# Scores of a half from 32 matmuls over 64 rows instead of 64 over 32 rows, keys kept in four masked copies

### What does this kernel compute?

```
h = relu(tok(x))                                   # [128, 16, 256]
xn = layernorm(h)
q = (xn @ Wq + bq).reshape(B, S, 16, 16)
latent = xn @ Wl + bl                              # 64 wide
k = (latent @ Wk + bk).reshape(B, S, 16, 16)
v = (latent @ Wv + bv).reshape(B, S, 16, 16)
attn = softmax(einsum('bihd,bjhd->bhij', q, k) * 16 ** -0.5)
h = h + einsum('bhij,bjhd->bihd', attn, v).reshape(B, S, 256) @ Wo + bo
h = h + moe(layernorm(h))                          # top 4 of 16 experts, and the shared pair
```

### Which lines change?

The two parts of the scores become one. A matmul takes 64 rows (four heads) of the queries and streams 128 columns of keys, which lie in four copies, each masked to one of the four heads (`hmask`, made once from the masks of even and odd heads). That is 32 matmuls a half in eight array tiles of 64 by 32, where the upper 64 rows write bank b0 and the lower 64 rows bank b1, and no barrier is left in the step. `ke` writes four copies for each of the two halves of the model's width, eight activations where it had four. `pv` reads the attention in the new order of blocks. The order of all four engines is written anew, and the two tables that keep scatters and matmul bursts apart are changed: `sc.5` waits for three scatters instead of two, `pv.4` and `sc.7` for none, `pv.5` for five, and `s2.1` has no gate any more.

```diff
-PE_ORDER = """h0.0 h0.1 h0.2 tr1.0 h0.3 q.0 tr1.1 lat.0 tr1.2 lat.1 kv.0 tr1.3 q.1 sc.0 kv.1 q.2 lat.2 sc.1 lat.3 q.3 kv.2 kv.3 pv.0 sc.2 pv.1 wo.0 sc.3
-wo.1 h0.4 pv.2 h0.5 tr2.0 tr2.1 wo.2 tr1.4 lg.0 lat.4 lg.1 q.4 pv.3 tr2.2 tr1.5 kv.4 rank.1 lat.5 wo.3 q.5 h0.6 kv.5 lg.2 sc.4 h0.7 tr2.3
-tr1.6 lg.3 lat.6 sc.5 q.6 tr1.7 kv.6 lat.7 pv.4 sc.6 rank.3 q.7 kv.7 sc.7 pv.5 wo.4 wo.5 pv.6 tr2.4 wo.6 lg.4 pv.7 tr2.5 lg.5 wo.7 tr2.6
-lg.6 gu.0 rank.5 tr2.7 gu.1 lg.7 gu.2 sd.0 gu.3 rank.7 gu.4 gu.5 tab.7 gu.6 sd.1 gu.7 sd.2 sd.3"""
-ACT_ORDER = """relu.0 relu.1 xn1.0 relu.2 te1.0 xn1.1 relu.3 xn1.2 qe.0 te1.1 late.0 xn1.3 late.1 te1.2 ve.0 ke.0 te1.3 qe.1 sel.0 ve.1 ke.1 exp.0 late.2
-qe.2 sel.1 p32.0 late.3 qe.3 exp.1 ke.2 ve.2 p32.1 ve.3 ps.0 sel.2 ke.3 ps.1 exp.2 p32.2 sel.3 xn2.0 relu.4 ps.2 xn2.1 relu.5 exp.3 te2.0
-te2.1 xn1.4 p32.3 te1.4 lge.0 xn1.5 late.4 lge.1 xn2.2 qe.4 ps.3 te2.2 te1.5 ve.4 ke.4 late.5 qe.5 relu.6 ke.5 lge.2 xn2.3 ve.5 sel.4 xn1.6
-relu.7 te2.3 te1.6 exp.4 lge.3 late.6 xn1.7 p32.4 sel.5 qe.6 te1.7 ve.6 ke.6 exp.5 ps.4 late.7 sel.6 p32.5 qe.7 exp.6 ve.7 ke.7 p32.6 sel.7
-ps.5 exp.7 xn2.4 ps.6 p32.7 te2.4 lge.4 xn2.5 ps.7 te2.5 xn2.6 lge.5 te2.6 lge.6 xn2.7 si.0 te2.7 si.1 lge.7 si.2 si.3 si.4 si.5 si.6 si.7"""
-DVE_ORDER = """ln1.0 ln1.1 ln1.2 ln1.3 iota.0 smx.0 sum.0 brow.0 smx.1 T.0 sum.1 T.1 ps2.0 smx.2 ps2.1 sum.2 dn2.0 T.2 dn2.1 smx.3 ln1.4 ps2.2 sum.3 ln1.5
-dn2.2 T.3 rtA.1 rtB.1 ps2.3 sl.1 wj.1 dn2.3 ln1.6 smx.4 ln1.7 sum.4 rtA.3 T.4 smx.5 rtB.3 sum.5 sl.3 smx.6 wj.3 sum.6 T.5 ps2.4 T.6 smx.7
-ps2.5 dn2.4 sum.7 dn2.5 ps2.6 T.7 dn2.6 ps2.7 rtA.5 dn2.7 rtB.5 sl.5 gm.0 wj.5 gm.1 rtA.7 gm.2 rtB.7 sa.0 sl.7 gm.3 tb.7 gm.4 wj.7 tc.7 gm.5
+PE_ORDER = """h0.0 h0.1 h0.2 tr1.0 h0.3 lat.0 tr1.1 q.0 lat.1 tr1.2 kv.0 q.1 lat.2 q.2 sc.0 kv.1 tr1.3 kv.2 sc.1 lat.3 sc.2 q.3 pv.0 kv.3 pv.1 wo.0 sc.3
+wo.1 h0.4 pv.2 tr2.0 h0.5 lg.0 tr2.1 wo.2 lg.1 pv.3 h0.6 tr1.4 tr1.5 tr2.2 lat.4 wo.3 lg.2 q.4 rank.1 lat.5 kv.4 tr2.3 tr1.6 h0.7 q.5 lg.3
+sc.4 lat.6 q.6 tr1.7 kv.5 lat.7 kv.6 rank.3 sc.5 pv.4 sc.6 q.7 wo.4 kv.7 pv.5 sc.7 tr2.4 wo.5 lg.4 pv.6 wo.6 tr2.5 pv.7 lg.5 wo.7 tr2.6 lg.6
+gu.0 rank.5 tr2.7 gu.1 lg.7 gu.2 sd.0 gu.3 rank.7 gu.4 gu.5 tab.7 gu.6 sd.1 gu.7 sd.2 sd.3"""
+ACT_ORDER = """relu.0 relu.1 xn1.0 relu.2 te1.0 xn1.1 relu.3 late.0 xn1.2 te1.1 qe.0 late.1 xn1.3 te1.2 ve.0 ke.0 late.2 qe.1 qe.2 sel.0 ve.1 ke.1 exp.0
+ke.2 sel.1 te1.3 ve.2 p32.0 late.3 exp.1 sel.2 qe.3 p32.1 ps.0 exp.2 ke.3 ps.1 ve.3 p32.2 sel.3 xn2.0 relu.4 exp.3 ps.2 te2.0 xn2.1 relu.5
+lge.0 p32.3 te2.1 xn1.4 lge.1 xn1.5 ps.3 xn2.2 relu.6 te1.4 te1.5 te2.2 late.4 xn1.6 lge.2 qe.4 xn2.3 late.5 ve.4 ke.4 te2.3 relu.7 qe.5
+lge.3 te1.6 sel.4 late.6 xn1.7 qe.6 te1.7 ve.5 exp.4 late.7 ke.5 p32.4 ve.6 ke.6 sel.5 ps.4 sel.6 exp.5 qe.7 exp.6 ve.7 p32.5 ke.7 p32.6
+ps.5 xn2.4 sel.7 te2.4 exp.7 lge.4 ps.6 p32.7 xn2.5 te2.5 ps.7 xn2.6 lge.5 te2.6 lge.6 xn2.7 si.0 te2.7 si.1 lge.7 si.2 si.3 si.4 si.5 si.6
+si.7"""
+DVE_ORDER = """ln1.0 ln1.1 ln1.2 ln1.3 iota.0 smx.0 sum.0 brow.0 smx.1 T.0 sum.1 smx.2 T.1 ps2.0 sum.2 ps2.1 dn2.0 T.2 smx.3 dn2.1 sum.3 ps2.2 ln1.4 ln1.5
+T.3 dn2.2 rtA.1 ps2.3 ln1.6 rtB.1 dn2.3 sl.1 wj.1 ln1.7 rtA.3 smx.4 rtB.3 sum.4 sl.3 T.4 wj.3 smx.5 ps2.4 smx.6 sum.5 dn2.4 T.5 sum.6 T.6
+ps2.5 smx.7 dn2.5 sum.7 ps2.6 T.7 dn2.6 ps2.7 rtA.5 dn2.7 rtB.5 sl.5 gm.0 wj.5 gm.1 rtA.7 gm.2 rtB.7 sa.0 sl.7 gm.3 tb.7 gm.4 wj.7 tc.7 gm.5
 gm.6 sa.1 gm.7 sa.2 sa.3"""
-POOL_ORDER = """rs1.0 rs1.1 rs1.2 rs1.3 iota.0 rs2.0 rs2.1 rs1.4 rs1.5 rs2.2 s0.1 rs2.3 rs1.6 s1.1 rs1.7 s2.1 s3.1 s0.3 s1.3 rs2.4 s2.3 rs2.5 rs2.6 s3.3
+POOL_ORDER = """rs1.0 rs1.1 rs1.2 rs1.3 iota.0 rs2.0 rs2.1 rs1.4 rs1.5 rs2.2 rs1.6 rs2.3 s0.1 rs1.7 s1.1 s2.1 s3.1 s0.3 rs2.4 s1.3 rs2.5 s2.3 rs2.6 s3.3
 rs2.7 s0.5 s1.5 s2.5 s3.5 s0.7 s1.7 s2.7 s3.7"""
-CLEAR_OF = {(0, 0): (4, 4), (0, 1): (5, 4), (0, 2): (6, 4), (0, 3): (7, 5), (1, 1): (8, 6), (1, 2): (8, 7), (1, 3): (8, 8)}
-SCATTERED = {('sc', 4): 1, ('sc', 5): 2, ('pv', 4): 3, ('sc', 7): 5, ('pv', 6): 6, ('pv', 7): 7}
+CLEAR_OF = {(0, 0): (4, 4), (0, 1): (5, 4), (0, 3): (7, 5), (1, 1): (8, 6), (1, 2): (8, 7), (1, 3): (8, 8)}
+SCATTERED = {('sc', 4): 1, ('sc', 5): 3, ('pv', 5): 5, ('pv', 6): 6, ('pv', 7): 7}
 def steps(order):
...
         bq_s = sb("bq_s", [P, KD])
-        bk_e = sb("bk_e", [P, 2, KD])
+        bk_e = sb("bk_e", [P, 4, KD])
+        pairs_of = sb("pairs_of", [P, 2])
+        hmask = sb("hmask", [P, 4])
         row = sb("row", [P, 2 * D + NE])
...
         even, odd = col[:, C_EVEN:C_EVEN + 1], col[:, C_ODD:C_ODD + 1]
-        mask = even, odd
         before = sb("before", [P, P], BF16)
...
             ot.append(sb(f"ot{i}", [P, KD, HC], over=f"xnt{i}"))
-            keo.append(sb(f"keo{i}", [P, KD, 2, HC]))
+            keo.append(sb(f"keo{i}", [P, KD, 4, HC]))
             pt.append(sb(f"pt{i}", [P, NB, Q], over=f"keo{i}"))
...
         x_in, scat, ffn_in = [sem(f"x_in{i}") for i in range(STREAMS)], pair("scat"), sem("ffn_in")
-        iotas, consts, pool_consts, half_done = sem("iotas"), sem("consts"), sem("pool_consts"), sem("half_done")
+        iotas, consts, masks, pool_consts, half_done = (sem(x) for x in ("iotas", "consts", "masks", "pool_consts", "half_done"))
         wtok_mm, wtok_done, brow_mm, brow_step, brow_done = (sem(x) for x in ("wtok_mm", "wtok_done", "brow_mm", "brow_step", "brow_done"))
         h0_mm, h0_done = sem("h0_mm"), sem("h0_done")
         ln_bn, ln_mv, ln_neg, ln_var, ln_rs, ln_nmr = (pair(x) for x in ("ln_bn", "ln_mv", "ln_neg", "ln_var", "ln_rs", "ln_nmr"))
         xn_done, xn_tr, xnt_done = (pair(x) for x in ("xn_done", "xn_tr", "xnt_done"))
         lat_mm, lat_done, q_mm, q_done = (sem(x) for x in ("lat_mm", "lat_done", "q_mm", "q_done"))
         kv_mm, k_done, v_done = (sem(x) for x in ("kv_mm", "k_done", "v_done"))
-        sc_half, sc_mm, sc_even, sc_done, sm_max, sm_sub, sm_exp, sm_sum, sm_rc = (
-            sem(x) for x in ("sc_half", "sc_mm", "sc_even", "sc_done", "sm_max", "sm_sub", "sm_exp", "sm_sum", "sm_rc"))
+        sc_mm, sc_even, sc_done, sm_max, sm_sub, sm_exp, sm_sum, sm_rc = (
+            sem(x) for x in ("sc_mm", "sc_even", "sc_done", "sm_max", "sm_sub", "sm_exp", "sm_sum", "sm_rc"))
         p_done, p_odd, pt_done, pv_half, pv_mm, ot_odd, ot_done = (sem(x) for x in ("p_done", "p_odd", "pt_done", "pv_half", "pv_mm", "ot_odd", "ot_done"))
...
                     pe.wait_ge(v_done, n)
-                    for half in range(2):
-                        for m in range(KD):
-                            for t in range(HT):
-                                at_out = half * HC + (m * HT + t) * 2 * Q
-                                for r in range(NQ):
-                                    for b in range(2):
-                                        g = 2 * b + half
-                                        rows_g, rows_r, tok = slice(g * Q, g * Q + Q), slice(r * Q, r * Q + Q), t * P + r * Q
-                                        last = pe.matmul((b0, b1)[b][rows_r, at_out:at_out + 2 * Q], q_s[i][rows_g, m, tok:tok + Q],
-                                                         keo[i][rows_g, m, :, tok:tok + Q], start=True, stop=True, tile_position=(g * Q, r * Q))
-                        if half == 0:
-                            last.then_inc(sc_half, 1)
-                            pe.wait_ge(sc_half, n)
+                    for m in range(KD):
+                        for t in range(HT):
+                            at_out = (m * HT + t) * 4 * Q
+                            for r in range(NQ):
+                                for a, b in enumerate((b0, b1)):
+                                    rows_a, rows_r, tok = slice(a * 64, a * 64 + 64), slice(r * Q, r * Q + Q), t * P + r * Q
+                                    last = pe.matmul(b[rows_r, at_out:at_out + 4 * Q], q_s[i][rows_a, m, tok:tok + Q], keo[i][rows_a, m, :, tok:tok + Q],
+                                                     start=True, stop=True, tile_position=(a * 64, r * Q))
                     last.then_inc(sc_mm, 1)
...
                                         r = 2 * b + half
-                                        rows_g, rows_r, blk = slice(g * Q, g * Q + Q), slice(r * Q, r * Q + Q), ((g * KD + m) * HT + t) * 2
+                                        rows_g, rows_r, blk = slice(g * Q, g * Q + Q), slice(r * Q, r * Q + Q), ((g // 2 * KD + m) * HT + t) * 4 + g % 2 * 2
                                         last = pe.matmul((b0, b1)[b][rows_g, at_out:at_out + 2 * Q], v_s[i][rows_r, t, m * P + g * Q:m * P + g * Q + Q],
...
                     for m in range(KD):
-                        for h in range(2):
-                            last = act.activation(keo[i][:, m, h, :].rearrange("p (t n) -> p t n", t=HT), ps[i][:, :, m * P:m * P + P], ACT.Identity, bias=bk_e[:, h, m:m + 1], scale=mask[h])
+                        for h in range(4):
```

(16 more changed lines are left out.)

### What did one profiled run look like?

The page is one execution under the profiler, slowest core; times in us unless marked ns, Lnnn a source line. Parts: engine busy times, 40 slices in busy tenths (PEclk is TensorE's granted clock), DMA queues, the critical chain, the costliest instruction groups (busy, mean ns, idle before and its releaser), DMA issues.

```text
span 389.4 us, 9818 instructions
## 1 busy us (share of the span) xinstructions
PE 331.6 (85%) x3540; PEld 257.5 (66%) x3540; DVE 182.5 (47%) x622; ACT 169.6 (44%) x333; POOL 160.5 (41%) x205
## 2 busy tenths in 40 slices
PE   3996969998985999899991999999999999970955
PEld 1575747776754667464560788888888888850955
DVE  1312757986968555487530132223222322221981
ACT  1474764968555133441000344444444444431423
POOL 0320002317635545167772055555555555561000
PEclk9996979999675576899996699999999999995698
DMA  7289100002212111022583545455455555205993
GB/s 213 88 301 405 43 3 3 2 7 86 84 36 88 59 53 67 1 84 104 169 277 116 141 151 168 126 182 168 130 175 166 150 168 167 70 4 180 413 375 112
DMA packets 30014, 51.94 MB, mean 133 GB/s; under 512 B 5514, under 2 KB 21135, under 8 KB 29968
## 3 DMA queue, kind: packets, MB, share of 16 engines
q1 hardware_dynamic: 23056, 34.00, 26.9%
q0 software_dynamic: 6912, 17.32, 12.5%
HBM read 29.53 MB, written 23.86 MB: 137 GB/s over the span
## 4 chain that ended last, share of the span: by engine, by line
PE 61%; issue 11%; POOL 8%; DMA 7%; ACT 5%; DVE 4%; SPq 3%; POOLq 1%; DVEq 0%
PE banks L561 18%; PE banks L578 8%; POOL xs L1046 7%; PE banks L552 5%; DMA yl<-yr 4%; PE banks L474 4%; PE banks L415 4%; PE banks L444 4%; PE banks L461 3%; PE banks L385 2%; PE banks L570 2%; PE banks L528 2%; SPq L360 2%; PE banks L375 2%; ACT keo L656 1%
## 5 line engine op out<-in xcount | busy, mean ns | idle before, releaser
L1067 POOL DMA_INDIRECT yr<-ys,yidx x80 | 77.9, 973 | 67.4 <-DVE yidx L962 53.9
L1046 POOL DMA_INDIRECT xs<-xn,idx x64 | 63.1, 986 | 54.3 <-issue 19.3
L561 PE MATMUL banks<-ffn,xts 128*128 x320 | 77.6, 386 | 0.0
L561 PEld LDWEIGHTS banks<-ffn,xts 128*128 128x128 f32 x320 | 58.8, 194 | 6.8 <-issue 0.2
L998 DVE TENSOR_TENSOR hb<-g_s,banks 128x256 f32<-128x256 f32 x40 | 16.8, 420 | 76.4 <-ACT g_s L710 76.4
L578 PE MATMUL banks<-ffn,hts 128*128 x160 | 41.2, 380 | 0.6 <-DVE hts L1003 0.6
L710 ACT ACTIVATE g_s<-banks 128x256 f32<-128x256 f32 x40 | 15.4, 384 | 56.4 <-PE banks L561 56.4
L552 PE MATMUL banks<-ident_s,xb 128*128 128x128 f32 x160 | 25.4, 284 | 9.8 <-DMA xb<-xs 9.0
L691 ACT ACTIVATE xts<-banks 128x512 f32<-128x512 f32 x40 | 23.9, 597 | 21.8 <-PE banks L552 19.8
L1023 POOL TENSOR_TENSOR rstd<-mv,rstd 128x2 f32<-128x2 f32 x16 | 3.6, 224 | 67.8 <-DVE mv L740 67.7
L528 PE MATMUL banks<-xn2t,ffn 128*128 128x512 f32 x64 | 30.6, 627 | 0.4 <-issue 0.4
(11 more groups left out here) (158 smaller groups left out, 537.3 us busy)
## 6 DMA issues: line engine op xcount, KB each, us to landing
xb<-xs SPq DMA_DIRECT2D x80, 136.0 KB, 2.2
yl<-yr SPq DMA_DIRECT2D x16, 512.0 KB, 9.6
ffn<-ffn_w SPq DMA_DIRECT2D x18, 384.0 KB, 8.0
xs<-zero SPq DMA_DIRECT2D x17, 136.0 KB, 2.7
out_t<-out_s SPq DMA_DIRECT2D x8, 256.0 KB, 5.9
yr<-ys,yidx POOLq DMA_INDIRECT x80, 2.6
x_s<-x_t SPq DMA_DIRECT2D x8, 128.0 KB, 3.1
xs<-xn,idx POOLq DMA_INDIRECT x64, 2.5
```

The costliest lines, as they stand in the source:

```text
L561: last = pe.matmul(banks[:, 1 + p % 2, j * D:(j + 1) * D].rearrange("p (a i) -> p a i", a=2), xts[:, p % XT, j, k, :], w[j][0][:, k, :, :] ...
L1046: pool.indirect_dma_start(xs, bass.IndirectOffsetOnAxis(ap=idx[:, c * NT + t, j:j + 1], axis=0), xn2[2 * c + t // HT][:, t % HT, :], None, ...
L1067: pool.indirect_dma_start(yr, bass.IndirectOffsetOnAxis(ap=yidx[:, p % YB, j:j + 1], axis=0), ys[:, p % YB, j, :], None, bounds_check=TOK ...
```

### How fast was the old version?

| | |
|---|---|
| median of 3 runs | 391.34 us (390.67 to 394.01) |
| the profiled execution | 391.19 us, of which 389.4 us lie between its first and last instruction |
| mean granted clock of TensorE | 0.877 of full speed |
| busy: PE, PEld | 331.6 us (85%), 257.5 us (66%) |
| busy: DVE, ACT, POOL | 182.5 us (47%), 169.6 us (44%), 160.5 us (41%) |

### What happened to the run time?

New time over old: 0.9733, so faster.

The changed kernel takes 380.66 us (median of 4 runs, 380.1 to 383.17), the kernel before 392.53 beside it (4 runs, 390.67 to 394.01). The ratio is 0.9733, with a 95% interval of 0.968 to 0.9786. The profiled execution is at 380.1, 378.3 of it between its first and last instruction, with a mean granted clock of 0.900 (0.877 before); that is 11.1 less than the profiled one before. The forecast was 386.6 with a range from 379 to 395.

What follows compares the result with a forecast made beforehand. The prediction took the chain of waits up to the first of the last 32 scatter issues on POOL, at 166.95, as the bound. Its terms 0 − 3 − 1.6 = −4.6 on 391.19 gave 386.6 us, range 379 to 395.

Steps and rivals of the forecast that it cites:

- the forecast alone: The main forecast of 386.6 us without its rivals, with its own range of 382.5 to 391 and chance 0.52.
- the prediction's own marks of being wrong: Signs: A off by over 4 us, `keo` waits over 5, clock much different from 112 to 160, scatters awaiting halves 6, 7.
- A: End of step `sc.6`, at 112.19 before; forecast to change by 0, between −3.4 and +4.1 us.
- The scores: Each `sc` step on PE: 1.1 us at the high clock and some 2.0 at the low, saving 0.65 and 0.4.
- the rival in which they cost what they did: Scores save nothing; four steps on the chain add 2.6 us to the forecast, 389.2 us; chance 0.15.
- The copies: `ke` on ACT: four more activations at 0.455 us each, 1.82 a half and 14.6 us in all.
- The first rival: ACT becomes the bound through the dearer copies: slower, about 394 us, or 396 with a low clock; chance 0.18.
- Up to the end of wo.1: Kernel start to the end of wo.1, at 64.5 before: no change taken, −3 to +1.5 us.
- From wo.1 to A: +2.6 us to the end of sc.4 from reordered steps, then −3 to 0 from there to A.
- From A to the end of pv.6: 27.35 us before: −3 with a clock rising underway, between a gain of 0.3 (low clock) and 7.5 (high).
- From pv.6 to the scatter: To the scatter issue at 166.95: −1.6 us as `lg.5` follows `pv.7` directly; 3.6 more at high clock, or 0.
- the third rival: Clock stays high through wo.4, wo.5, wo.7 and gu.0: −12.7 us, about 378.5 us; chance 0.15.

Runs made afterwards that it cites:

- e8: Changed kernel with one barrier put back between the two halves of each step of scores; 382.84 us.
- e3: Changed kernel with each 128-column matmul of the scores split into two of 64, so 256 instructions a step, still no barrier; 386.49 us.
- e4: Changed kernel with the four key copies written by four activations instead of eight and the key bias left out; 376.4 us.
- e5: Changed kernel with both gate tables emptied, so scatters and matmul bursts no longer wait for each other; 380.03 us.
- e7b: Changed kernel with eight matmuls of unused result filling PE's 2.37 us wait ahead of sc.5; 380.26 us.
- e9: Kernel before the change with 32 small unused matmuls (128 instructions) added behind PE's first eight; 389.64 us.
- e10: Kernel before the change with the load of the experts' weights held back until the embedding of half 4 is done; 390.87 us.
- e11: Changed kernel with 32 small unused matmuls (128 instructions) added behind PE's first eight; 378.55 us.
- e12: Changed kernel with copies in four activations, rank.5 ahead of gu.0 and four matmuls on zeros at the very start; 372.73 us.

### Why the prediction came out as it did

The sign and the stated range held, but the result lies below the 382.5 to 391 that the forecast alone gave itself: the gain was 11.1 in the profiled executions where 4.6 were forecast. One of the prediction's own marks of being wrong came up, A moving by more than 4 us: it moved by 5.2. By the steps:

**The scores, 1.1 us at the high clock and 2.0 at the low: right** (1.16 and 1.96), and so the rival in which they cost what they did fell. By the prediction's own figures eight rounds with the tail are some 1.2 (7 × 0.13 + 0.30), not 1.1. The 0.61 saved a step (1.77 − 1.16) answer to 0.31 for the barrier (e8) and 0.33 for the halved instructions (e3). The Trainium skill, *TensorE: Matmul & The Clock Gate*, Part 1, has starts of matmuls never closer than about 25 ns; here 64 pairs in 1.16 us are 18 ns apart, and the measurement decides.

**The copies, 0.455 us each: right** (3.74 to 3.80 for eight, forecast 1.93 + 1.82 = 3.75). PE's waits for `keo` add up to 3.1, below the 5 that I had set as the mark. The first rival did not come as slower, but its mechanism is there: e4, e5 and e7b agree that behind sc.4 ACT's copies, not gates and not PE, set the pace.

**Up to the end of wo.1, taken as 0 between −3 and +1.5: this step failed**, with −4.2 (the end of wo.1 at 60.27, and at 59.54 and 58.29 in e5 and e7b, whose PE has the same code up to there). The prediction read one unnamed wait of 3.02, had it eaten by PE's wait for ke.1, and did not look at the 1.81 and 1.66 behind it in sc.2 and pv.1, nor at what they do to wo.0 (3.43 at the low clock, 1.99 after). All three go. In the new kernel PE waits in this stretch instead, 2.67 for ke.1 and 4.16 for te1.3 behind ke.2 (3.79) and two short steps of ACT, and yet ends wo.1 earlier. That the waits for instructions carry this is shown by the experiments from three sides: with 256 instructions a step they return (e3) and wo.1 is 3.2 later; they move with the count (e9); one of them goes when the DMA engines are free (e10); and the packets of instructions give every one its place. What is left to argue is their price at the end: of e3's 5.8 us, 0.33 a step is the slower step itself and the rest these waits with the clock that falls behind them, which no run parts.

**From wo.1 to A: right.** +2.0 and −3.0 where +2.6 and 0 to −3 stood. The reason was only half right: not the gate of three scatters rules sc.5, as e5 shows, but ke.5 on ACT, done at 99.65, 0.1 before the step.

**From A to the end of pv.6: right in size, in part by luck**, −3.5 against −3, with pv.5 at A + 9.2 (A + 10 to 13 was forecast). pv.5 waits for T.5, so again not for its gate. The clock rose, but earlier than assumed, and fell again while PE waited for T.5 (0.83 from 113 to 116, 0.50 from 116 to 119): wo.4 took 2.00, pv.5 and sc.7 were done by A + 13.7 instead of A + 16, and wo.5, forecast as mixed, took 3.78.

**From pv.6 to the scatter: mechanism right, size too small**, −3.4 against −1.6. lg.5 does follow pv.7 without the 1.56. The rest came from the clock, which the forecast kept low: gu.0 took 3.67 and wo.7 3.14, 1.7 and 0.64 less, while 0.8 was lost between the ends of pv.6 and pv.7. That is a part of the third rival (378.5), and the result lies nearer to it than to the forecast; but 4.2 of the gain lie ahead of the end of wo.1, where that rival changes nothing, so the nearness is in part luck. The faster gu.0 doesn't recur: in e4, e5, e7b, e8 and e11 it took 5.37 again.

### What carries over to other kernels?

Look through every wait in a dense burst that the profile puts down to "issue", not only the longest. If such waits lie a fixed number of instructions apart, fewer and larger instructions are worth more than the busy time that they save: here 0.33 a step in busy time, and 5.8 us in all. When a step is rewritten for one engine, cost what it adds to the engine that feeds it; here the eight copies on ACT kept 4.3 us that four larger ones gave back.

### What did the runs show of the hardware?

Bursts of small matmuls outrun their instructions. The waits, 0.3 to 3 us, fall at places a multiple of 256 instructions apart, and the queue that the profile calls `instruction` shows the same block: the DMA queues of the kernel before, and then of the new one (packets, MB, share).

```profile
q8 instruction: 29, 0.48, 0.5%
```

```profile
q8 instruction: 25, 0.41, 0.5%
```

A packet is 16384 bytes in the trace; 29 of them stand beside 7585 instructions of PE, 25 beside 6561, so one to each 256, and the 1024 instructions saved (8 steps × 128) are four packets. The Trainium skill, *Runtime: NRT & Kernel Launch*, Instruction fetch mechanics, has instructions refilled in such blocks of 256, fetched by DMA while the block before is executed, at a cost that is mostly hidden. The block agrees with these rows. That the cost is hidden does not where 128 pairs run in 1.77 us, a packet takes 0.9 to 1.8 us and PE goes on 1.2 us or more after it; the measurement decides. What PE does in those 1.2 us no run shows.

The column of the granted clock stands at 1.00 from the first microsecond, but the first embeddings run at the rate of 1.2 GHz: four matmuls 2.08 us at 8.38 in the kernel before, four of the same shape 1.13 at 64.83. Matmuls on zeros from 1.27 us on end that before the first useful step (e12). Without them the end of it varies: the embedding of half 3 took 2.08 in the new kernel and 1.16 in e7b, whose code is the same up to there. Durations, not the column, tell it.
